# The last cross attention's fill moved into the wide-head attention's slots, both in one program

## The edit

The small attention's builder, called with `held`, no longer writes its slots out but hands each engine's slot function to the wide attention, whose blocks then interleave them: slot -8 behind wide slot 11, slots -7 to -5 behind 12, -4 and -3 behind 13, -2 and -1 behind 14, slot 0 behind 15. Wide slots 16 and 17 are gone as such. Their pieces are steps inside and between small slots 0 to 3: output projection and first moments of element 14 and the values of 15 in slot 0, the output of 15 at the end of the first half of slot 1, and so on. Rows are zeroed one stack at a time, the first behind wide slot 14, the second behind 15, the third between small slots 1 and 2, and a stack's DMA waits for its own rows. PSUM banks of the wide attention are laid out anew (probabilities' transpose in banks 2 and 3, outputs in 4, the three projection banks in 5, 7 and 6) and the small attention's transposed inputs move from OT to the end of VW's buffer, so that both fit side by side. What is computed stays the same.

```diff
-                         layer=None):
+                         layer=None, held=None):
...
-                sp.wait_ge(rows_zeroed, 3)
+                sp.wait_ge(rows_zeroed, min(b // 2, 2) + 1)
...
+        if held is not None:
+            held["sync"] = slot
+            return
...
-        def slot(t):
+        def slot(t, between=None, behind=None):
...
                     queries_and_keys(t + 5)
+                if between:
+                    between()
+            if behind:
+                behind()
...
+            held["tensor"] = slot
+            held["freed"] = {"turned": xt_ready, "projected": k_ready, "maxima": mt_ready}
...
-        if steps:
-            nc.vector.tensor_copy(sb["c2"][:], sb["r_c0"][:].to_broadcast([D, S])).then_inc(c_ready, 1)
         if routes:
             nc.vector.memset(sb["oneb"][:], 1.0).then_inc(compared, 1)
             nc.vector.tensor_scalar(sb["causalf"][:], sb["causalf"][:], 0.0, None, ALU.is_equal).then_inc(compared, 1)
-        for space in sb["stack_space"]:
-            nc.vector.memset(space, 0.0).then_inc(rows_zeroed, 1)
+        def prepare(r):
+            nc.vector.memset(sb["stack_space"][r], 0.0).then_inc(rows_zeroed, 1)
+            if steps and r == 0:
+                nc.vector.tensor_copy(sb["c2"][:], sb["r_c0"][:].to_broadcast([D, S])).then_inc(c_ready, 1)
+        if held is not None:
+            held["prepare"] = prepare
+        else:
+            for r in range(3):
+                prepare(r)
...
-        at = (5, 6) if tile == 0 else (7, 7) if late else (0, 1)
+        at = (5, 6) if tile == 0 else (6, 6) if late else (0, 1)
...
+FOLLOWING = {B - 5: (-8,), B - 4: (-7, -6, -5), B - 3: (-4, -3), B - 2: (-2, -1)}
+
+
+def wide_head_attention(nc, block, ctx, banks, sb, X, layer, follow):
...
+    S_ps, PT_ps, O_ps = banks[:, 0:2, :], banks[:, 2:4, :], banks[:, 4, :]
+
+    bank_a, bank_b, bank_c = banks[:, 5, :], banks[:, 7, :], banks[:, 6, :]
...
+                if i >= B - 4:
+                    pe.wait_ge(follow["freed"]["turned"], i - (B - 4) + 1)
...
+                if i >= B - 3:
+                    pe.wait_ge(follow["freed"]["projected"], i - (B - 3) + 1)
...
-        for i in range(-LEAD, B + LAG):
+        for i in range(-LEAD, B):
             slot(i)
+            if B - 5 <= i < B - 2:
+                pe.wait_ge(xt_ready, i + 3)
+                pe.wait_ge(v_ready, 2 * i + 2)
+            if i == B - 2:
+                pe.wait_ge(k_ready, 2 * B)
+                pe.wait_ge(v_ready, 2 * (B - 1))
+            for t in FOLLOWING.get(i, ()):
+                follow["tensor"](t)
+
+        def last_values(u):
+            values(B - 1, u, 1)
+
+        def last_but_one_output():
+            pe.wait_ge(v_ready, 2 * B)
+            output(B - 2)
+            last_values(0)
+
+        def last_probs():
+            transpose_probs(B - 1, 1)
+            pe.wait_ge(y_ready, B - 1)
+
+        def last_output():
+            pe.wait_ge(follow["freed"]["maxima"], 1)
+            output(B - 1)
+            pe.wait_ge(y_ready, B)
+        follow["tensor"](0, last_but_one_output, last_probs)
+        last_values(1)
+        pe.wait_ge(pt_ready, 2 * B)
+        follow["tensor"](1, None, last_output)
+        for t in range(2, B + 7):
+            follow["tensor"](t)
...
-        for i in range(-LEAD, B + LAG):
+        for i in range(-LEAD, B):
             slot(i)
+            for t in FOLLOWING.get(i, ()):
+                follow["scalar"](t)
+
+        def last_probs():
+            output_out(B - 1, 0)
+            probs_out(B - 1, 1)
+
+        def last_output():
+            output_out(B - 1, 1)
+        follow["scalar"](0, last_probs)
+        follow["scalar"](1, last_output)
+        for t in range(2, B + 7):
+            follow["scalar"](t)
...
+                second_normalised(z)
+        for i in range(-LEAD, B):
             slot(i)
+            if i >= B - 2:
+                follow["prepare"](i - B + 2)
+            for t in FOLLOWING.get(i, ()):
+                follow["vector"](t)
+        def moments_last_but_one():
+            first_moments(B - 2)
+
+        def second_moments_last_but_one():
+            second_moments(B - 2)
+
+        def second_moments_last():
+            second_moments(B - 1)
+        follow["vector"](0, moments_last_but_one)
+        first_normalised(B - 2)
+        follow["vector"](1, second_moments_last_but_one)
+        second_normalised(B - 2)
+        first_moments(B - 1)
+        dve.wait_ge(o_ready, 2 * B)
+        follow["prepare"](2)
+        follow["vector"](2)
+        first_normalised(B - 1)
+        follow["vector"](3, second_moments_last)
+        second_normalised(B - 1)
+        for t in range(4, B + 7):
+            follow["vector"](t)
...
-        for i in range(-LEAD, B + LAG):
+        for i in range(-LEAD, B):
             slot(i)
+            for t in FOLLOWING.get(i, ()):
+                follow["gpsimd"](t)
+        follow["gpsimd"](0)
+        slot(B)
+        follow["gpsimd"](1)
+        follow["gpsimd"](2)
+        slot(B + 1)
+        for t in range(3, B + 7):
+            follow["gpsimd"](t)
+
+
+    @block.sync
+    def _(sp):
+        for t in range(-8, B + 7):
+            follow["sync"](t)
...
-        sb["xT2"] = sb["OT"][:].rearrange("p r c -> p (r c)")[:, 0:6 * S].rearrange("p (k c) -> p k c", k=3)
+        sb["xT2"] = sb["VW"][:].rearrange("p r w -> p (r w)")[:, 2048:2048 + 6 * S].rearrange("p (k c) -> p k c", k=3)
...
+        follow = {}
         with ExitStack() as early, nc.Block() as block:
             small_head_attention(nc, block, early, "layer0", banks, sb, X, [self0, cross0], later_loads=later_loads,
                                  late_loaded=late_loaded, layer=layer)
-            wide_head_attention(nc, block, early, ps, sb, X, layer)
-        with ExitStack() as later, nc.Block() as block:
-            small_head_attention(nc, block, later, "layer1", banks, sb, X, [cross1], own)
+            small_head_attention(nc, block, early, "layer1", banks, sb, X, [cross1], own, held=follow)
+            wide_head_attention(nc, block, early, banks, sb, X, layer, follow)
         recurrence_output(nc, banks[:, 0, :], sb, X, own, out)
```

More of the change, by code:

```diff
@@ L676, in later_weights, with slot @@
                 nc.scalar.activation(sb["r_c0"][:], sb["r_c00"][:], ACT.Copy, scale=2.0)
-        def slot(t):
+        def slot(t, between=None):
             i, o, n, zx, zg = t - 1, t - 2, t - 3, t - 5, t - 6
@@ L744, in slot @@
                 layer.scalar(act, 0, "biases")
+        if held is not None:
+            held["scalar"] = slot
+            return
         for t in slots_of:
@@ L859, in _ @@
             nc.vector.tensor_scalar(sb["causalf"][:], sb["causalf"][:], 0.0, None, ALU.is_equal).then_inc(compared, 1)
-        for space in sb["stack_space"]:
-            nc.vector.memset(space, 0.0).then_inc(rows_zeroed, 1)
+        def prepare(r):
+            nc.vector.memset(sb["stack_space"][r], 0.0).then_inc(rows_zeroed, 1)
+            if steps and r == 0:
+                nc.vector.tensor_copy(sb["c2"][:], sb["r_c0"][:].to_broadcast([D, S])).then_inc(c_ready, 1)
+        if held is not None:
+            held["prepare"] = prepare
+        else:
+            for r in range(3):
+                prepare(r)
+        if held is not None:
+            held["vector"] = slot
+            return
         for t in slots_of:
             slot(t)
-        if steps:
-            dve.wait_ge(c_ready, B + 1)
     @block.gpsimd
@@ L931, in slot @@
                 layer.pool(pool, 0, "scaled")
+        if held is not None:
+            held["gpsimd"] = slot
+            return
         for t in slots_of:
             slot(t)
-        pool.wait_ge(x_new, N)
 GELU_C = float(np.sqrt(2 / np.pi))
@@ L1338, in vector @@
             last.then_inc(ev["normed_dve"], 1)
-def wide_head_attention(nc, block, ctx, ps, sb, X, layer):
-    S_ps, PT_ps, O_ps, M_ps = ps
-    bank_a, bank_b, bank_c = S_ps[:, 2, :], S_ps[:, 3, :], M_ps
+FOLLOWING = {B - 5: (-8,), B - 4: (-7, -6, -5), B - 3: (-4, -3), B - 2: (-2, -1)}
+def wide_head_attention(nc, block, ctx, banks, sb, X, layer, follow):
+    S_ps, PT_ps, O_ps = banks[:, 0:2, :], banks[:, 2:4, :], banks[:, 4, :]
+    bank_a, bank_b, bank_c = banks[:, 5, :], banks[:, 7, :], banks[:, 6, :]
     def has(b):
@@ L1375, in _ @@
     def _(pe):
-        free = S_ps[:, 2, :]
+        free = PT_ps[:, 0, :]
         keep_busy(nc, sb, free, 6)
@@ L1428, in project, with output @@
             last.then_inc(done, 1)
+        def output(z):
+            after(pe, y_ready, z)
+            pe.wait_ge(o_ready, 2 * z + 2)
+            for c in range(PAIRS):
+                last = nc.tensor.matmul(bank_b[:, 0:D], sb["OT"][:, c // HP, (c % HP) * S:(c % HP + 1) * S],
+                                        sb["d_o"][:, c * D:(c + 1) * D], start=(c == 0), stop=(c == PAIRS - 1))
+            last.then_inc(out_done, 1)
         def slot(i):
@@ L1445, in slot @@
             if has(z):
```

(37 more changed lines are left out.)

## The computation

```python
x = _layernorm(x + _L0_attn_ref(x, ...))              # 16 heads of 8
x = _layernorm(x + _L0_xattn_ref(x, ctx_1024, ...))   # 16 heads of 8, rope, causal
x = _layernorm(x + _L0_ffn_ref(x, ...))               # routed tokens, attention and MLP
x = _layernorm(x + _L1_attn_ref(x, ...))              # 16 heads of 64, "wide"
x = _layernorm(x + _L1_xattn_ref(x, ctx_1024, mask))  # 16 heads of 8, key mask
x = _layernorm(x + _L1_ffn_ref(x, ...))               # recurrence over the 16 batches
...
def _L1_attn_ref(x, adaptive_scale, Wq, bq, Wk, bk, Wv, bv, Wo, bo, gamma, beta):
    ...
    scores = jnp.einsum('bnhd,bmhd->bhnm', Q, K)
    scores = scores * (SCALE * adaptive_scale)[None, :, None, None] / TEMP
    w = jax.nn.softmax(scores, axis=-1)
    attn = jnp.einsum('bhnm,bmhd->bnhd', w, V).reshape(B, N, H * HD)
    y = x + (attn @ Wo.T + bo)
    mu = jnp.mean(y, axis=-1, keepdims=True)
    var = jnp.var(y, axis=-1, keepdims=True)
    return (y - mu) / jnp.sqrt(var + EPS) * gamma + beta
```

## Baseline

| | |
|---|---|
| time, median of 3 runs | 701.4 us (701.08 to 703.41) |
| profiled execution, own time | 694.93 us |
| its span | 693.1 us |
| mean granted TensorE clock | 0.954 |
| PE busy | 570.9 us (82%) |
| DVE busy | 508.6 us (73%) |
| ACT busy | 387.2 us (56%) |
| POOL busy | 294.9 us (43%) |

### Its profile

How to read it: one execution, slowest core, us unless ns; L and a number is a source line. 1 busy time by engine, 2 the same in 40 slices (tenths; PEclk the granted TensorE clock), 3 DMA queues, 4 the chain that set the end, 5 groups by cost and what they waited for, 6 DMA issues and landing times. The chain is left out here.

```text
span 693.1 us, 18977 instructions
## 1 busy us (share of the span) xinstructions
PE 570.9 (82%) x7349; PEld 456.5 (66%) x7376; DVE 508.6 (73%) x1206; ACT 387.2 (56%) x817; POOL 294.9 (43%) x501
## 2 busy tenths in 40 slices
PE   1588898999998778879999999999984578988750
PEld 1366777777766655767788887888863356777640
DVE  5458788777887788878888897777754277887427
ACT  1468866656654411457666776766652367776423
POOL 1224566555432330134544555554553335542315
PEclk9869999999999999999999999999998699999985
DMA  4355654222220000000000000000000423220001
GB/s 139 90 171 149 188 135 120 70 55 63 71 48 3 2 0 1 1 1 1 2 1 2 1 2 1 1 2 1 1 1 1 98 55 87 48 66 22 2 0 61
DMA packets 41224, 30.63 MB, mean 44 GB/s; under 512 B 2736, under 2 KB 39344, under 8 KB 40496
## 3 DMA queue, kind: packets, MB, share of 16 engines
q1 hardware_dynamic: 40704, 29.13, 16.0%
q10 hardware_dynamic: 432, 0.29, 0.2%
HBM read 9.49 MB, written 1.05 MB: 15 GB/s over the span
## 5 line engine op out<-in xcount | busy, mean ns | idle before, releaser
L752 DVE TENSOR_REDUCE mx<-banks 128x8 f32<-128x1024 f32 x96 | 117.4, 1223 | 62.3 <-PE banks L404 62.0
L1714 POOL TENSOR_TENSOR P<-P,rinv 128x1024 f32<-128x1024 f32 x32 | 60.9, 1902 | 77.8 <-DVE rinv L1632 77.8
L1426 PE MATMUL banks<-xT,loaded_last 128*128 128x128 f32 x512 | 66.5, 279 | 1.2 <-ACT VW L1109 0.8
L1426 PEld LDWEIGHTS banks<-xT,loaded_last 128*128 128x128 f32 x512 | 60.7, 192 | 3.5 <-issue 1.0
L623 ACT ACTIVATE P<-banks 128x1024 f32<-128x1024 f32 x48 | 49.5, 1030 | 23.9 <-PE banks L422 23.8
L623 ACT ACTIVATE PT<-banks 128x1024 f32<-128x1024 f32 x48 | 49.3, 1028 | 23.8 <-PE banks L422 23.6
L873 POOL TENSOR_TENSOR ve<-mv,eps 128x1 f32<-128x1 f32 x48 | 9.2, 192 | 121.1 <-DVE mv L805 121.1
L1536 ACT ACTIVATE QW<-banks,d_qbs,d_qs 128x128 f32<-128x128 f32 x128 | 48.1, 460 | 15.9 <-PE banks L1426 15.9
L422 PE MATMUL banks<-big,minus 64*128 64x128 bf16 x768 | 55.8, 222 | 0.0
L1528 ACT ACTIVATE PT<-banks 128x1024 f32<-128x1024 f32 x32 | 32.8, 1025 | 37.6 <-PE banks L1407 37.6
L1628 DVE TENSOR_REDUCE rsum<-P 128x8 f32<-128x1024 f32 x32 | 39.0, 1218 | 17.9 <-ACT P L1523 17.8
(11 more groups left out here) (326 smaller groups left out, 1601.0 us busy)
## 6 DMA issues: line engine op xcount, KB each, us to landing
KW<-big SPq DMA_DIRECT2D x102, 128.0 KB, 2.6
VW<-big SPq DMA_DIRECT2D x42, 128.0 KB, 2.6
loaded_last<-in_last_dram SPq DMA_DIRECT2D x2, 768.0 KB, 4.8
loaded_late<-in_late_dram SPq DMA_DIRECT2D x1, 1026.0 KB, 5.8
loaded_late<-in_late_dram SPq DMA_DIRECT2D x1, 1025.5 KB, 5.8
ctx<-in_ctxT_dram SPq DMA_DIRECT2D x1, 1024.0 KB, 5.2
QW<-in_repeat_dram SPq DMA_DIRECT2D x1, 1024.0 KB, 5.6
kmask<-in_mask_BxS_ik_dram SPq DMA_DIRECT2D x1, 1024.0 KB, 5.2
```

Source lines behind the costliest of these rows:

```text
L752: nc.vector.tensor_reduce(sb["mx16"][:, :, 4 * g:4 * g + 4], S_ps.rearrange("p j (e k) -> p j e k", k=S), op=ALU.max, axis=AX.X).then_inc( ...
L1426: last = nc.tensor.matmul(bank[:, e * S:(e + 1) * S], weight[:, pair * 128:(pair + 1) * 128], sb["xT"][:, q, :], start=True, stop=True)
L1714: nc.gpsimd.tensor_tensor(sb["P"][:, u, :, :], sb["P"][:, u, :, :], bc(sb["rinv"][:, u, :], 2, S), ALU.mult).then_inc(p_ready, 1)
```

## Measured

Run time went down by 2.6%.

| | before | after |
|---|---|---|
| time, median | 701.24 us (700.89 to 703.41, 4 runs) | 683.24 us (682.23 to 684.57, 4 runs) |
| profiled execution, own time | 694.93 us | 683.71 us |
| its span | 693.1 us | 681.7 us |
| PE busy | 570.9 us (82%) | 573.7 us (84%) |
| mean granted clock | 0.954 | 0.952 |

The ratio is 0.9741, with a 95% interval of 0.9702 to 0.978: 18 us less.

The account below looks back on a forecast made before the run. The kernel was taken to be bound at the seam by the order of work, not an engine. Terms: -30.2 + 6.8 + 2 + 5 - 2 = -18.4 us, so 683 us, 8 times in 10 within 677 to 691.

Parts of the forecast that it names:

- The hole, 30.2 us: Between wide slot 15's values product and the first small scores: taking out the serial stretch saves 30.2 us at most.
- The fill costs wide slots 8.8 us: In wide slots 11 to 14, where TensorE has hardly any room: 6.8 us of products, about 2 of handing over.
- The interleaved last steps cost 5 us: In small slots 0 and 1: moved outputs, values products and a transposition take 7.3 us, 5 counted because TensorE had idle time.
- 2 come back from the clock: In small slots 0 to 2, which took 17.6 us partly at a low clock: the full clock gives 2 us back.
- The memsets lie on VectorE, which has slack: The memsets were given no cost in the sum, as VectorE is busy 5.75 us of 8.
- The strongest way to end slower: Eight fill slots: eviction waits over 2 us each, plus first stacks late behind VectorE's wide work, give 704 us; slower 0.03.

## Review

### Why the prediction was right

The forecast was 683 us, by a gain of 18.4 us; measured were 683.24 us and a gain of 18.0. The mechanism was right: the serial work between the two attentions goes, and less comes back than goes. Three of the terms were mis-sized, and the closeness of the number is in part luck.

Two words are used below. The fill is the small attention's slots -8 to -1, which bring its first stacks into place, and the last steps are the output projections, values products and normalisations of the wide attention's elements 14 and 15, once wide slots 16 and 17.

**The main cause.** Between the end of wide slot 15's values product and the first scores of the small attention lay 30.2 us of serial work: what was left of the last two elements, the start of a second program, then projections, splits and copies. In the changed kernel the scores begin at 524.00, as that values product ends (522.97 and 1.09 us). The experiments show that it is the overlap that pays. With both attentions in one program and nothing interleaved the kernel took 695.56 us against 701.03; with the fill alone interleaved 691.14, with the last steps alone 691.33, and with both 683.24. In the traces the seam (from the last maxima of wide slot 11 to those of small slot 4) takes 117.0 us before, 114.0 in one program without interleaving, 109.5 with the fill alone, 110.1 with the last steps alone, and 101.4 with both. Over one plain program the fill alone saves 4.5 us and the last steps alone 3.9, both together 12.6: 4.2 us more than the two savings added. Half of these 4.2 are in the stretch from the last wide to the first small maxima, the other half in small slots 0 to 4. Two things go with the halves. With the fill moved and the last steps left, TensorE stood 8.34 us waiting for VectorE; with the last steps moved and the fill left, the first of them ran at the lower clock (an output projection in 3.62 us instead of 2.02). How the 4.2 us divide between such causes was not measured.

**Step by step.**
- *The hole, 30.2 us.* Right: TensorE goes from the values product straight into the first scores.
- *The fill costs wide slots 8.8 us (6.8 of products, 2 of hand-over).* Too much: 5.55 us in the changed kernel, 5.56 with the fill alone. One wait of 1.57 us for ScalarE's copy of the values stands in it, but the projections, which were counted at 0.71 us each, overlap (0.60 and 0.59 us, begun 0.43 apart).
- *The interleaved last steps cost 5 us, since 2.3 of their 7.3 fall into TensorE's idle time, and 2 come back from the clock: net 3.* This is the step that was mis-sized most. From the first small scores to the last maxima of small slot 4, 9.2 us were lost. These are the stretches in the kernel before and in the changed one (columns: us, then the busy us of PE, PEld, DVE, ACT and POOL, the granted clock, and DMA):

```profile
545.28:571.29 26.01, 20.08 (x299) 14.86 (x301) 16.77 (x30) 14.79 (x29) 6.82 (x8) 0.76 0.26 63
...
524.00:559.19 35.19, 26.06 (x373) 21.16 (x373) 25.15 (x49) 17.48 (x33) 14.87 (x26) 0.85 0.24 57
```

  TensorE's busy time grew by 6.0 us, and its idle time did not absorb any of that: it grew too, from 5.9 to 9.1 us. Two waits for VectorE account for more than the growth. The first small maxima begin 0.65 us after their scores in the kernel before and 5.86 us after in the changed one, because VectorE's order puts the X of element 13 ahead of them (a wait of 2.38 us for GpSimd's rstd, then a write of 1.17 us, which took 0.35 in the kernel before) and a memset of 1.76 us; TensorE fills part of that time with moved products and then stands for 2.67 us. In small slot 2 another memset holds the first maxima up, and TensorE stands for 1.94 us. The clock gave little back: within these stretches it was at 0.50 for 12.6 us before and for 10.2 after.
- *The memsets lie on VectorE, which has slack.* Wrong where it mattered: a share of 5.75 us in 8 says nothing of what stands just behind the memset in the order. Two of the three were on the path.
- *The strongest way to end slower, stops of over 2 us at each fill slot.* It did not happen; the whole fill cost 5.55 us.

The errors have opposite signs and cancel in part (3.3 us too much for the fill, 6.2 too little for the last steps and the clock together); with them the seam gains 15.6 us where 18.4 were forecast. The gain between the medians is larger than those 15.6 us for two reasons. The profiled execution of the kernel before was one of its quicker ones; in a second trace of it, at 700.59 us, the seam was 0.4 us longer, which makes 16.0. And that trace reached the last maxima of wide slot 11 at 458.7 us, not 454.3, with four falls of the granted clock between 224 and 286 us that the first trace did not have; the changed kernel's trace reached them at 457.8, with such falls too (at 0.50 for 13.7 us between 234 and 306). So the forecast hit its number partly by luck: 16 us come from the change as the traces show them, and what is left of the 18 lies in parts of the program that it did not touch, within the spread between executions.

**Two causes that I had priced low.** The boundary between two programs is more than its own 0.3 us. It makes the first engine that is done wait for the last: TensorE stood idle for 5.45 us before it. With one program and nothing else the first small maxima came 5.0 us earlier (3.0 net at the seam, with the clock at 0.50 for 31 us there instead of 24). I had this within the 30.2 us, so the sum did not suffer. And the clock: with TensorE kept busy by added products through the seam of the kernel before, the seam took 4.3 us less (696.42 us in all, ratio 0.9961, 0.9923 to 0.9998), where I had given the clock 2 us. The changed kernel's granted clock was at 0.50 for 10 us between 531 and 559 us, that of the first trace of before for 24 between 527 and 561. Some of the 16 us are therefore clock, and holding the clock up in the old order of work was worth about 4 in all; how the 16 divide exactly was not measured, since fewer waits and a higher clock come together. In the kernel before the clock fell at 527.2 us, when TensorE had stood idle since 524.9; with the added products in that idle time it did not fall. This agrees with the Trainium skill, "TensorE: Matmul & The Clock Gate", section "What's actually happening", which says that the gate passes only part of the clock pulses unless TensorE has lately been busy.

**The new PSUM banks** had no part in it: with them alone and still two programs the ratio was 0.9981 (0.9933 to 1.0028), and the seam's stretches were within 0.2 us of those of the kernel before.

### What to carry to other kernels

Where one pipeline drains and the next fills, measure the serial stretch on the engine that both need (here 30 us on TensorE) and overlap both sides: over one program with nothing interleaved one side alone brought 4.5 or 3.9 us, the two brought 12.6. Give each interleaved piece its price on every engine's order, not only on the busiest: a memset and a normalisation in VectorE's order made the first maxima start 5.2 us later behind their scores while VectorE as a whole had slack. And before a trace is taken as the kernel before, compare its own time with the median; here 6 us of it were the execution's and not the kernel's.

### What the hardware showed that I had not expected

The kernel before runs at about 694 or about 701 us: 4 and 15 of 19 executions, and 3 and 16 of another 19. Two traces of it differ by 5.7 us in span, and 4.4 of them lie ahead of wide slot 11, where TensorE's granted clock is at 0.50 for 13.7 us, in four falls between 224 and 286 us, in the slower trace and never in the other. What makes it fall in one execution and not in the next no run shows.

The chain that splits the maxima on VectorE, four operations of 128x16 that TensorE waits for, is now and then stretched while GpSimd works beside it. This is the changed kernel in small slot 3; L940 is GpSimd's subtraction, L784 and L612 a cast of that chain and TensorE's transposition behind it:

```profile
553.57 1.16 POOL L940 TENSOR_TENSOR big<-big 128x512 f32<-128x512 f32 x1
...
553.68 1.07 DVE L784 CAST mxb<-mx_left 128x16 bf16<-128x16 f32 x1
...
555.31 0.26 PE L612 MATMUL banks<-identb,mxb 128*128 128x128 bf16 x1 [2.39 <-DVE mxb L786]
```

The cast takes 0.17 us in the median of its 48 and 1.07 here, and ends with GpSimd's instruction (554.75 and 554.73); in small slot 1 the second operation took 1.08 us beside the same instruction. The Trainium skill, "SBUF — State Buffer", section "SBUF: two separate sides", tells of a port pair that VectorE and GpSimd share and that one of them holds for a whole instruction while the other is blocked. The times agree with that, but no run here took GpSimd's work away to show it. The kernel before has such cases as well (1.01 us at 566.90), so it is no cost of the change alone.
